# Expert rows stored as two half-precision parts and loaded through a transposing transfer

## The diff under test

`h2` is kept as f32 and gets a second buffer `h2x`, whose 256 words of a row hold 256 half-precision high parts and 256 low parts. ScalarE writes the high parts (`c_high`) and GpSimd the low ones (`c_low`) in every pipeline step, and the scatter sends `h2x` and waits for them. Each tile's rows are loaded by one transposing transfer of 128 x 512 half-precision elements, on SyncE's queue, into one of four buffers (two before) that `m_up` reads directly. `m_transpose_x` and `m_copy_x` are gone. A load waits until the second `m_up` of four tiles before has ended.

```diff
-        h2 = c2((QT, XW))
+        h2, h2x = c2((QT, D)), c2((QT, XW))
+        h2_high, h2_low = (h2x.bitcast(f16)[:, :, D * n:D * (n + 1)] for n in range(2))
...
-        EARLY_BUFFERS, LATE_BUFFERS = Carve(FREE_B), Carve(FREE_Z)
-        xin = [EARLY_BUFFERS((D,)) for _ in range(2)]
+        EARLY_BUFFERS, LATE_BUFFERS = Carve(-(-FREE_B // 8) * 8), Carve(FREE_Z)
+        xT4 = [EARLY_BUFFERS((2 * DC, 128), f16) for _ in range(4)]
+        xTh, xTl = ([a[:, DC * n:DC * (n + 1)] for a in xT4] for n in range(2))
         meta = [EARLY_BUFFERS((XW - D,)) for _ in range(6)]
-        xTh, xTl = ([EARLY_BUFFERS((DC, 128), f16) for _ in range(2)] for _ in range(2))
         gs = EARLY_BUFFERS((F,))
...
+            def turned_rows(row):
+                return x_rows[ds(row, 128), 0:D].bitcast(f16)
+
             def load_rows(i, row):
-                k = i % 4
-                sp.wait_ge((s["m_xT_ps0"], s["m_xT_ps1"])[k % 2], i // 2 + 1)
-                sp.dma_start(xin[k % 2], x_rows[ds(row, 128), 0:D]).then_inc((s["m_x0"], s["m_x1"])[k % 2], 16)
+                if i >= 4:
+                    sp.wait_ge(s["m_u_ps"], i - 3)
+                    sp.sem_inc(s["m_sent"], 1)
+                sp.dma_start_transpose(xT4[i % 4], turned_rows(row)).then_inc(s[f"m_x{i % 4}"], 16)
...
                 r = sp.value_load(tile_in[0:1, ds(i, 1)], min_val=0, max_val=PADROW)
-                sp.wait_ge((s["m_xT_ps0"], s["m_xT_ps1"])[k % 2], use + 1)
-                sp.dma_start(xin[k % 2], x_rows[ds(r, 128), 0:D]).then_inc((s["m_x0"], s["m_x1"])[k % 2], 16)
+                sp.wait_ge(s["m_u_ps"], i - 3)
+                sp.sem_inc(s["m_sent"], 1)
+                sp.dma_start_transpose(xT4[k], turned_rows(r)).then_inc(s[f"m_x{k}"], 16)
                 sp.wait_ge((s["m_sc0"], s["m_sc1"])[k % 2], use * 16 - 16)
                 sp.dma_start(meta[k], x_rows[ds(r, 128), D:XW]).then_inc(s[f"m_meta{k}"], 16)
...
             load_meta(1, 1, first * REGION + 128)
+            load_rows(2, first * REGION + 256)
+            load_meta(2, 2, first * REGION + 256)
+            load_rows(3, first * REGION + 384)
+            load_meta(3, 3, first * REGION + 384)
...
-            G, U, XT, AT, Y = 1, 2, 5, (7, 6), 4
-
-            def m_transpose_x(par, use, to=XT):
-                pe.wait_ge((s["m_x0"], s["m_x1"])[par], use * 16)
-                for c in range(DC):
-                    last = tr(bank(to, (DC, 128))[:, c], xin[par][:, 128 * c:128 * (c + 1)], ident)
-                last.then_inc((s["m_xT_ps0"], s["m_xT_ps1"])[par], 1)
-
-            def m_up(i, par, e, which, chunks=range(DC)):
+            G, U, AT, Y = 1, 2, (7, 6), 4
+
+            def m_up(i, k, turn, e, which, chunks=range(DC)):
                 if which == 0:
-                    pe.wait_ge(s["m_xT"], i + 1)
+                    pe.wait_ge(s[f"m_x{k}"], turn * 16 + 16)
...
                 for c in chunks:
-                    for n, (xp, wp) in enumerate(((xTh[par], WH), (xTh[par], WL), (xTl[par], WH))):
+                    for n, (xp, wp) in enumerate(((xTh[k], WH), (xTh[k], WL), (xTl[k], WH))):
                         last = mm(bank((G, U)[which], (F,)), xp[:, c], flat(wp[:, ds(e, 1), c, F * which:F * (which + 1)]),
                                   start=(c == 0 and n == 0), stop=(c == DC - 1 and n == 2))
...
-            def m_first_half(i, par, use, e):
-
-                m_up(i, par, e, 0)
+            def m_first_half(i, k, turn, e):
+
+                m_up(i, k, turn, e, 0)
                 if later(i):
-                    m_transpose_a(i - 1, 1 - par)
-                if use is not None:
-                    pe.wait_ge(s["m_xT"], i + 1)
-                    m_transpose_x(1 - par, use)
-                m_up(i, par, e, 1)
+                    m_transpose_a(i - 1, (k + 1) % 2)
+                m_up(i, k, turn, e, 1)
...
+            def c_high(c):
+                act.wait_ge(s["b_h2"], c + 1)
+                A(h2_high[0:T], h2[0:T], ACT.Copy).then_inc(s["b_high"], 1)
...
                 z_exps(k1, 0, 1)
                 c_copy_h2(k0)
+                c_high(k0)
                 m_early_silu(k0, 1)
...
-            def m_copy_x(par, use, i):
-                dve.wait_ge((s["m_xT_ps0"], s["m_xT_ps1"])[par], use + 1)
-                x_ps = bank(2 if isinstance(i, int) and i == 0 else 5, (DC * 128,))
-                V.tensor_copy(flat(xTh[par]), x_ps).then_inc(s["m_xT_high"], 1)
-                dve.wait_ge(s["m_xT_high"], i + 1)
-                V.tensor_tensor(flat(xTl[par]), x_ps, flat(xTh[par]), ALU.subtract).then_inc(s["m_xT"], 1)
...
                     m_copy_a(i - 1)
-                    m_copy_x((k + 1) % 2, 2 * j + (k + 1) // 2 + 1, i + 1)
                     m_gate(i, k % 4, j + k // 4)
...
+            def c_low(c):
+                po.wait_ge(s["b_high"], c + 1)
+                P.tensor_tensor(h2_low[0:T], h2[0:T], h2_high[0:T], ALU.subtract).then_inc(s["b_low"], 1)
...
                     po.wait_ge(s["b_dest"], c + 1)
+                    po.wait_ge(s["b_low"], c + 1)
                     take_wait()
...
+                                         in_=h2x[0:T, t], in_offset=None).then_inc(s["b_scat"], 16)
...
                 c_rms(m1)
+                c_low(m1)
                 c_stat(k0)
```

More of the change, by code:

```diff
@@ L266, in build @@
         dnow = c2((2, QT), i32)
-        h2_id = h2.bitcast(i32)[:, :, ID]
+        h2_id = h2x.bitcast(i32)[:, :, ID]
         raw_d = (pool[:, WDW // 2:WDW // 2 + FC * D], pool[:, WDW // 2 + FC * D:WDW // 2 + 2 * FC * D],
@@ L326, in build @@
         b_lg_ps b_lmx b_lexp b_both b_cnt_ps b_dest b_scat b_h2_free
-        m_dve m_counts m_maps m_zero m_fill m_x0 m_x1 m_xT_ps0 m_xT_ps1 m_xT_high m_xT m_g_ps m_u_ps m_silu m_a m_aT_ps m_aT_high
+        m_dve m_counts m_maps m_sent m_fill m_x0 m_x1 m_x2 m_x3 b_high b_low m_g_ps m_u_ps m_silu m_a m_aT_ps m_aT_high
         m_aT m_y_ps m_y m_meta0 m_meta1 m_meta2 m_meta3 m_gate m_sc0 m_sc1
@@ L403, in _ @@
             row = lambda v: v.rearrange("(o n) -> o n", o=1)
-            for free, n in ((s["tok_h0"], 1), (s["tok_h1"], 1), (s["b_h2_st"], 16), (s["b_h2_free"], 1), (s["m_y"], 1),
-                            (s["m_xT_ps0"], 1), (s["m_xT_ps1"], 1)):
+            for free, n in ((s["tok_h0"], 1), (s["tok_h1"], 1), (s["b_h2_st"], 16), (s["b_h2_free"], 1), (s["m_y"], 1)):
                 sp.sem_inc(free, n)
@@ L516, in _ @@
             free_h2(LAST - 1)
-            load_rows(2, first * REGION + 256)
-            load_meta(2, 2, first * REGION + 256)
             keep_h2(LAST)
-            load_rows(3, first * REGION + 384)
-            load_meta(3, 3, first * REGION + 384)
             def fill(*experts):
@@ L526, in fill @@
                     sp.dma_start(x_rows[ds(n + e * REGION, 128), :], zer[:]).then_inc(s["m_fill"], 16)
-            sp.wait_ge(s["m_zero"], 1)
+            sp.wait_ge(s["m_counts"], 1)
             sp.dma_start(x_rows[PADROW:PADROW + 128, :], zer[:]).then_inc(s["m_fill"], 16)
-            sp.wait_ge(s["m_counts"], 1)
+            sp.wait_ge(s["m_counts"], 2)
             fill(0, 1, 2, 3, 4, 5)
@@ L908, in m_begin @@
                     first.append(pe.value_load(first_e[0:1, 0:1], min_val=0, max_val=NE - 1))
-                    m_transpose_x(0, 1, U)
-                    m_up(0, 0, first[0], 0)
+                    m_up(0, 0, 0, first[0], 0)
             def m_early_up(c, i, which, *chunks):
                 if final(c):
[L914 to L919, removed]
+                    m_up(i, i, 0, first[0], which, chunks)
             def m_early_a(c, i):
@@ L940, in step @@
                 c_transpose_context(m1)
-                m_early_x(m1, 1)
                 z_scores(k0, 9)
@@ L963, in step @@
                 m_early_up(m1, 1, 1, 0, 1)
-                m_early_x(m1, 2)
                 z_shift(k0, 4, 5)
@@ L991, in m_turn_maps, with m_four_steps @@
                 last.then_inc(s["m_tab_ps"], 1)
-            def m_four_steps(j, last=False, known=None):
+            def m_four_steps(j, known=None):
                 e = dict(known or {0: expert(4 * j), 2: expert(4 * j + 2)})
@@ L998, in m_four_steps @@
                     m_down(4 * j + (k - 1), e[k - 1])
-                    m_first_half(4 * j + (k + 1), (k + 1) % 2, None if last and k == 4 else 2 * j + (k + 4) // 2, e[k + 1])
+                    m_first_half(4 * j + (k + 1), (k + 1) % 4, j + (k + 1) // 4, e[k + 1])
                     if known is None:
@@ L1009, in _ @@
                 m_four_steps(j)
-            m_four_steps((TILES - 2) // 4 - 1, last=True)
+            m_four_steps((TILES - 2) // 4 - 1)
             m_down(TILES - 2, expert(TILES - 2))
@@ L1159, in c_copy_h2 @@
             @optional
+            def c_high(c):
+                act.wait_ge(s["b_h2"], c + 1)
+                A(h2_high[0:T], h2[0:T], ACT.Copy).then_inc(s["b_high"], 1)
+            @optional
             def c_copy_h2(c):
@@ L1168, in c_route_exp @@
                 for t in range(QT):
```

(23 more changed lines are left out.)

## The program it belongs to

```python
flat = hn.reshape(b * s, d)                 # 4000 rows of 256
probs = jax.nn.softmax(flat @ Wr, axis=-1)  # 8 experts
topv, topi = jax.lax.top_k(probs, 2)
...
g = jnp.einsum('td,edf->etf', flat, Wg)     # 256 -> 512
u = jnp.einsum('td,edf->etf', flat, Wu)
a = jax.nn.silu(g) * u
o = jnp.einsum('etf,efd->etd', a, Wd)       # 512 -> 256
moe_out = jnp.einsum('te,etd->td', w, o)
out = jnp.clip(residual + moe_out, -100.0, 100.0)
```

## Where the time went without the edit

| | |
|---|---|
| median of three runs | 1009.11 us (1006.48 to 1009.24) |
| profiled execution | 1006.78 us, span 1005.0 us |
| PE, DVE, ACT, POOL busy in the span | 904.3, 695.5, 528.0, 332.4 us |
| PE, DVE, ACT, POOL busy, 200 to 560 us (pipeline, 360 us) | 352.13, 325.00, 245.61, 158.55 us |
| PE, DVE, ACT, POOL busy, 760 to 960 us (expert loop, 200 us) | 199.53, 93.49, 74.31, 75.32 us |
| share of the DMA engines, 760 to 960 us | 0.38 |
| granted TensorE clock, 760 to 960 us | 1.00 |

### Its profile

One profiled execution on the slowest core, in us unless ns is written; L12 is line 12 of the kernel. 1 busy time (PEld: TensorE's weight loads), 2 busy tenths in 40 slices (PEclk: granted clock), 3 DMA queues, 4 the chain that ended last, 5 costly groups with the idle time before them and its releaser, 6 DMA issues.

```text
span 1005.0 us, 22354 instructions
## 1 busy us (share of the span) xinstructions
PE 904.3 (90%) x6397; PEld 590.7 (59%) x6398; DVE 695.5 (69%) x1928; ACT 528.0 (53%) x1153; POOL 332.4 (33%) x519
## 2 busy tenths in 40 slices
PE   7999965799999999999999978789999999999950
PEld 2787843556666666666656644456666666666630
DVE  6789734789999999999989877645444444545426
ACT  3877713367767666666676755533333333333320
POOL 1000002225444445554444342443333434333330
PEclk7999977799999999999999989999999999999985
DMA  6322100001001111110100224243333343333339
GB/s 162 112 84 78 50 1 0 2 2 34 27 25 29 29 32 32 32 29 25 27 27 26 72 73 127 77 93 60 58 56 62 54 64 54 60 57 60 58 47 312
DMA packets 67928, 58.00 MB, mean 58 GB/s; under 512 B 25245, under 2 KB 59583, under 8 KB 67888
## 3 DMA queue, kind: packets, MB, share of 16 engines
q1 hardware_dynamic: 43016, 33.47, 12.6%
q0 software_dynamic: 18416, 17.96, 11.0%
q10 hardware_dynamic: 6456, 6.06, 1.8%
HBM read 29.70 MB, written 27.18 MB: 57 GB/s over the span
## 4 chain that ended last, share of the span: by engine, by line
PE 76%; DVE 8%; DMA 5%; ACT 4%; issue 3%; SPq 1%; POOL 1%; POOLq 0%; DVEq 0%; ACTq 0%
PE bank L869 16%; PE bank L885 8%; PE bank L608 7%; PE bank L648 4%; PE bank L756 4%; PE bank L721 3%; PE bank L794 3%; PE bank L752 3%; PE bank L778 3%; PE bank L877 3%; PE bank L781 3%; PE bank L819 3%; PE bank L674 2%; DMA h_rows<-pool 2%; PE bank L803 2%
## 5 line engine op out<-in xcount | busy, mean ns | idle before, releaser
L869 PE MATMUL bank<-WH,pool 128*128 x560 | 190.7, 381 | 2.9 <-DVE pool L1710 2.9
L1723 DVE TENSOR_TENSOR pool<-bank,pool 128x256 f16<-128x256 f32 x140 | 52.9, 419 | 163.2 <-ACT pool L1188 153.7
L1584 DVE TENSOR_REDUCE pool<-bank 125x4 f32<-125x500 f32 x192 | 125.1, 673 | 12.8 <-PE bank L756 6.5
L2017 POOL DMA_INDIRECT h_rows<-pool x70 | 108.8, 1554 | 23.6 <-issue 22.5
L1139 ACT ACTIVATE pool<-bank 125x500 f32<-125x500 f32 x192 | 106.6, 614 | 8.5 <-PE bank L781 8.2
L885 PE MATMUL bank<-pool 128*128 x840 | 104.9, 274 | 4.0 <-DVE pool L1723 3.1
L869 PE MATMUL bank<-WL,pool 128*128 x280 | 106.7, 381 | 0.0
L1199 ACT ACTIVATE pool<-bank,pool 128x256 f32<-128x256 f32 x70 | 33.3, 475 | 128.4 <-PE bank L885 128.4
L885 PEld LDWEIGHTS bank<-pool 128*128 128x128 f16 x840 | 75.8, 97 | 37.6 <-issue 25.2
L1892 POOL TENSOR_TENSOR pool<-pool,mhalf 125x2 f32<-125x2 f32 x32 | 27.7, 864 | 209.7 <-DVE pool L1467 209.7
L1887 POOL TENSOR_TENSOR gate_p<-mhalf 1x1 f32<-1x1 f32 x134 | 27.3, 204 | 195.7 <-DMA h_rows<-pool 131.6
(11 more groups left out here) (277 smaller groups left out, 2006.4 us busy)
## 6 DMA issues: line engine op xcount, KB each, us to landing
pool<-x_rows SPq DMA_DIRECT2D x70, 128.0 KB, 2.2
pool<-in_L_ffn_Wg SPq DMA_DIRECT2D x16, 256.0 KB, 2.7
pool<-in_L_ffn_Wu SPq DMA_DIRECT2D x16, 256.0 KB, 3.0
pool<-in_L_ffn_Wd SPq DMA_DIRECT2D x8, 512.0 KB, 5.2
h_rows<-pool SPq DMA_DIRECT2D x16, 250.0 KB
pool<-h_rows SPq DMA_DIRECT2D x8, 448.0 KB
out<-pool ACTq DMA_DIRECT2D x8, 448.0 KB
x_rows<-pool SPq DMA_DIRECT2D x9, 134.0 KB, 3.1
```

What stands on the lines that cost most here:

```text
L869: last = mm(bank((G, U)[which], (F,)), xp[:, c], flat(wp[:, ds(e, 1), c, F * which:F * (which + 1)]), start=(c == 0 and n == 0), stop=(c = ...
L1584: V.tensor_reduce(heads_, bank(RING[n % 2], (2, 2, T), parts=T), AX.X, ALU.max).then_inc(s["b_s_max"], 1)
L1723: last = V.tensor_tensor(gaTl[:, half], bank((7, 6)[n], (2, 128)), gaTh[:, half], ALU.subtract)
L2017: P.indirect_dma_start(out=h2_rows, out_offset=bass.IndirectOffsetOnAxis(ap=meta_of(i, k).bitcast(i32)[:, NE:NE + 1], axis=0), in_=yo[par] ...
```

## On the chip

The edit cost 0.53% of the run time.

The changed kernel takes 1014.24 us (median of five runs, 1012.7 to 1014.48) against 1009.11 us: a ratio of 1.0053, 95% interval 1.0038 to 1.0067. It is slower by about 5 us. The profiled executions have spans of 1010.9 us after and 1005.0 us before.

The account below looks back on a forecast made before the run. TensorE, busy 199.53 of 200 us in the expert loop, was taken as the bound until another chain becomes the limit. 1009.1 - 9 (expert loop and its start) + 5 (pipeline) gave about 1005 us, range 994 to 1028.

Parts of the forecast that it names:

- 9 us gained around the expert loop: Expert tiles: 8 us gained in the loop plus about 1 us more around its start.
- I take 0.12 us for each tile, 8 us in the loop: Expert loop, 64 tiles: of at most 16 us from removed transposes, 8 us return, as TensorE then waits for VectorE's subtraction.
- the gap of 0.34 us: Expert loop: in one of two profiled tiles, subtraction ends 859.26, down weights load 859.60; up to 0.25 us gain expected.
- I charge 0.3 us a step, 5 us: Pipeline, 16 steps: ScalarE's added copy and GpSimd's added subtraction cost 5 us, despite idle time, because steps are tightly ordered.
- The strongest way to a slower kernel: Expert loop: transposing load occupies its queue about 5 us a tile, 64 times 0.35 us more, no gain; about 1036 us.

## Looking back

### Why the prediction was wrong

The forecast was a faster kernel, 1005 us: 9 us gained around the expert loop and 5 us lost in the pipeline. The kernel took 1014.24 us, 5 us more than before. **Main cause: what the new form of the rows costs ahead of the experts, 6.4 us in the pipeline's steps and 4.8 us in its last two, exceeds the 4.8 us that came back among the expert tiles.** (Another 1.1 us came back behind the tiles; with plain loads it did not, and its cause is not shown.) Two steps of the prediction failed: the gain in the loop was sized at 8 us and measured 2.2, and the transposing loads' issue ahead of the last shift of rows, 4.8 us at the end of the pipeline, was in no term. Point by point:

1. *"I take 0.12 us for each tile, 8 us in the loop."* This step failed. The 64 tiles of the loop gained 2.2 us (the accumulating transfers ran 9.2 us late at its start and 7.0 us at its end), 0.03 us a tile; the tiles ahead of it gained 2.6 us, where the prediction had about 1. The mechanism had been named: without the row transposes TensorE reaches the down projection earlier and waits for VectorE's subtraction of the gated product. The size was wrong because the 0.13 us between that subtraction and the next weight load was counted as slack. It is the time in which the wait is passed on: after the change it is again 0.13 us, now in every tile. Nearly all tiles before had it too, and took 4.58 us as they do after; the gap of 0.34 us, from which up to 0.25 us was expected, belonged to one of six longer tiles (4.75 to 4.94 us). The tile of 4.58 us is a chain: the down projection, the next tile's first up projection, the transposes of the gated product, then ScalarE's copies and VectorE's subtraction, which take 1.51 us to the next down projection. Before, the row transposes (0.22 us) and the second up projection (1.29 us) filled just these 1.51 us; after, the 0.22 us are idle time. With that wait split, so that the down projection begins on the high parts, and a plain transfer, a tile fell to 4.34 us and the kernel by 14 us; the same split wait in the kernel before gave 0.05%, within its interval, and a tile of 4.56 us. So the removed transposes are worth their full 0.22 us a tile, but only once that wait is out of the way.

2. *"I charge 0.3 us a step, 5 us"*, for two idle engines in tightly ordered steps. The size was near, the mechanism was not. The steps cost 6.4 us in all. A steady step grew by 0.56 us (27.75 to 28.31), and it is not the added work as such that does it but a meeting: GpSimd's subtraction of 1.15 us runs beside a copy of 128 half-precision elements on VectorE, which then takes 1.08 us in place of 0.19. VectorE has little room there (325 of 360 us busy), and 0.56 of the 0.89 us of that delay reach the step. With plain loads and the subtraction cut to one element of each row the step was 27.74 us, with ScalarE's new copy of 0.66 us still in it: that copy costs the step nothing. With the subtraction whole but later in the step the copy was at 0.19 us and the step at 27.91 us; GpSimd then ran beside another VectorE instruction (0.30 us in place of 0.18), which is argued, not shown, to be what was left. The Trainium skill, "SBUF — State Buffer", section "Who interferes with whom", says that GpSimd shares a pair of memory ports with VectorE, that copies can enter a mode which takes it, and that the one that comes second is blocked for the whole instruction of the first. The trace agrees: the copy began 0.12 us after the subtraction and ended 0.05 us after it. That it is the ports and nothing else, no run here shows.

3. *The end of the pipeline was in no term of the sum.* The prediction looked at the transposing transfer's rate and landing, not at its issue. It occupies SyncE's queue for 1.2 to 1.4 us, a plain one for 0.33 to 0.37. The change puts four such loads, in place of two plain ones, ahead of the last shift of rows, a transfer that attention of the last sequence needs: the shift was issued 8.45 us after the first load in place of 4.28, and TensorE waited 6.9 us for it where it had not waited. With plain transfers in the same places the wait was 2.8 us, the last two steps took 49.0 us in place of 53.3 (48.5 before the change), and the kernel fell from 1.0053 to 1.0005 times the kernel before. Of the 4.1 us less wait, about 0.8 are an earlier landing of the shift; the rest is the issue ahead of it.

4. *The strongest way to a slower kernel, a transposing transfer slower than a tile.* It was forecast at 5 us a tile on its queue and did not happen: in the loop a load took 1.2 us of the queue and landed in 3.2 us (median) where the plain one took 2.4, and the tile was 4.58 us with either. The kernel came out slower for other reasons, so that the measured time lies inside the stated range of 994 to 1028 us is luck.

The account closes roughly: with plain loads and the subtraction cut to one element of each row, both costs were gone and the kernel took 0.9959 times the kernel before, about 4 us less, near what the expert tiles gave back. What stays open: the trace puts 6.4 us on steps 1 to 14, while cutting the subtraction gave back 4.6 us of time; the single runs of that kernel lie between 1002.19 and 1006.85 us, and the remainder was not followed. Whether the changed kernel with its transposing loads would gain as much from the split wait was not tried, nor whether issuing two of the four loads behind the shift would save the wait.

### What to carry to other kernels

Before work is taken from the busiest engine, follow each of its waits one step back and ask which of them the work was covering; the gap between the releaser's end and the next start (0.13 us here) is not slack. Price a transfer by its issue as well as by its landing, and look at what stands behind it on the same queue. Work given to an idle GpSimd was not free here, because VectorE was in a short copy at that moment: look at the two engines side by side.

### What the runs showed of the hardware

- A copy of 128 half-precision elements on VectorE took 1.08 us beside a GpSimd subtraction of 512 elements, 0.19 us without: more than five times; no other VectorE instruction of the steady steps changed its mean by more than 15 ns.
- A transposing transfer of 128 x 512 half-precision elements took 1.2 to 1.4 us of SyncE's queue to issue, against about 0.35 us for the plain transfer of the same 128 KB. In the expert loop it landed only 0.8 us later (3.2 against 2.4 us).
- Behind the wait of 6.9 us TensorE's matmuls of 500 columns started 0.41 us apart, in the same step before 0.22 us; the granted clock was 0.50 of full speed from 632.0 to 635.6 us (the lower of its two levels, 1.2 of 2.4 GHz) and 1.00 from 636.5 us. The kernel before had such a stretch too, 619.6 to 622.1 us at 0.50, behind shorter waits (1.4, 0.7 and 1.1 us), but a shorter one: over 600 to 640 us the granted clock was 0.96 before and 0.89 after.
